# Four graph layers on one core: layers 1 to 4 weigh unprojected features, and the projections move behind the weighted sums

## The chip, the core and the metric

The program runs on one NeuronCore of a Trainium2 chip. The metric is the device time of one execution in microseconds (us); lower is better. All data is float32. Products between large operands are made of three float32r matmuls of a high and a low part each (hi by hi, hi by lo, lo by hi); the small projections are plain float32 matmuls.

## The reference

N = 3327 nodes with D = 256 features, one dense adjacency `adj` of N by N with few entries that are not zero. Each layer starts from `h = relu(layernorm(x))`, and its result is added to `x`.

```python
# layer 0
head = (adj > 0) / norm;  inc = adj + head;  x += (inc @ h) / inc.sum(-1)
# layer 1
attn_a = sigmoid([adj @ h, h] @ Wa.T + ba);  attn_b = sigmoid([adj @ h, h] @ Wb.T + bb)
g = h @ W_sa
e = where(adj != 0, exp(-leaky_relu(g @ a_left + (g @ a_right).T)), 0)
x += sigmoid(attn_a * ((e / e.sum(1)) @ g) + attn_b * (adj @ (h @ W_gcnb) + b_gcnb))
# layer 2
q, k, v = h @ Wq.T + bq, h @ Wk.T + bk, h @ Wv.T + bv
x += softmax(q @ k.T / 16 + 2 * adj) @ v
# layers 3 and 4, l = 0, 1, on h = relu(layernorm(x))
Wh, Ws = split(h @ W_stack[l])
h = leaky_relu((softmax(Wh @ Ws.T) * adj) @ Wh + h)
# end
out = x + h
```

## The kernel before

Nodes are padded to 26 blocks of 128. Layer 0 works row block by row block: DVE, ACT and POOL make the weights of a block, PE turns them in pieces of 512 columns (L746) and multiplies them with `values`, the high and low parts of h (L756, L759).

Layers 1 to 4 work on nine groups of columns, eight of three blocks (384 columns) and one of two (256). A group is passed in 13 steps, and each step takes two blocks of neighbours: the weights of a step are tiles of 128 by 2 by 384, transposed, so that they can be the moving operand. The accumulated result of a group, `out_t`, has features on partitions; `turn_out` (L1010) turns it back with two transposes of 128 columns a block (L1018), and two small products with ones give the sum of the weights (L1024).

- **Layer 1.** `prep_1` (PE L800, ACT L1178, DVE L1640) projects all 26 blocks of h, which lies turned in `ht_1`: L806 spreads `left` over the columns, L812 gives 256 projected values, `right` and the gates' share in 259 columns. The projected values go as high and low parts into `values2`, which lies in the place of `keys`; plain h goes into `values`. Then come 117 steps, with twelve products of the adjacency with `values` and twelve of the attention weights with `values2` each (L830, L832, L834). Per group, `mix` (L838), `turn_att` (L857) and `turn_h_1` (L871) make the result; the last group's part of these is put between the units of the next projection (`ONE_TAIL_PE`, after units 0, 1 and 5).
- **Layers 2 to 4.** `prep` (PE L924, ACT L1300, DVE L1784) makes keys (L933) and values (L939) of all 26 blocks, from turned features that SP has staged (`stage_ht`, L612). `query` (L944) projects a group's queries. Scores run 18 steps (`LEAD`) ahead of the products of weights and values: `scores` (L956, lines 967 to 969) fills one of three banks in turn, ACT (layers 3 and 4) or DVE (layer 2) moves them into a ring of 19 slots, DVE takes the maximum. `turn_tops` and `spread_tops` (L986) turn the maximum of a group, POOL or DVE subtracts it (L2101, L1873), ACT takes the exponential, DVE weighs and adds up in layers 3 and 4, ACT makes the high part (L1376), POOL the low part (L2093), and `multiply` (L989, lines 1002 to 1006) consumes them.

In what follows the first 18 steps of a layer, with scores alone, are its **lead**; the last 18, with products of weights and values alone, its **drain**. Every engine runs a list written out by hand, in order, and waits on semaphores: a wait holds back all that stands behind it on its engine. All transfers are issued by SP, in its own order.

```python
LEAD = 18
RING = 19
ADJ_RING = 3
POOL_SUBTRACTS = [t < PAIRS - LEAD + 4 or t % 3 == 0 for t in range(PAIRS)]
```

Of the kernel before, what the change touches and what calls it, by code (L numbers as in the profile page):

```python
# [20 lines left out]
P = 128  # L21
# [73 lines left out]
UNITS = sum(DC + -(-nb // 2) for nb in GB)  # L95
STORES = {2: 3, 3: 2, 4: 1}


def each(value):
# [4 lines left out]
    "wts_in": {2: 32, 3: 16, 4: 16}, "wq_in": {2: 32}, "wts_set": {2: 1}, "ht_staged": each(16 * (GROUPS - 2)), "ht_rest": each(16), "ht_in": each(16 * GROUPS),  # L104
    "base_in": each(16 * GROUPS), "extra_in": {4: 16 * GROUPS}, "adj_in": each(16 * PAIRS // ADJ_RING),
    "stored": {n: 16 * GROUPS * stores for n, stores in STORES.items()},
    "prep_mm": each(UNITS), "prep_hi": each(UNITS), "prep_lo": each(UNITS),
# [27 lines left out]
def turn_order(n):  # L135
# [18 lines left out]
    order += [("out", GROUPS - 1, k) for k in range(GB[-1])]  # L154
    if n < 4:
        order += [("h", GROUPS - 1, k) for k in range(GB[-1])]
# [5 lines left out]
TURN_OF = {n: {use: t for t, use in enumerate(TURN_ORDER[n])} for n in (2, 3, 4)}  # L162

# [60 lines left out]
def graph_layers(nc, x, adj, adj_t, adj_t_end, eye, low_pad, w_sa, a_sa, w_gcnb, b_gcnb, gate_w, gate_b, w_q, w_k, w_v, b_q, b_k,  # L224
                 b_v, w_stack, out):
    with ExitStack() as ctx:
# [16 lines left out]
        values = sb("values", [P, NB, 2, D], F32R)  # L243
        keys = sb("keys", [P, DC, 2, NP], F32R)

        values2 = keys[:].rearrange("p a b n -> p (a b n)").rearrange("p (j s d) -> p j s d", s=2, d=D)
# [70 lines left out]
        ht_1 = rows[:].rearrange("p k n -> p (k n)").rearrange("p (b c n) -> p b c n", c=DC, n=P)  # L317
# [31 lines left out]
        x_mid = [dram(f"x_mid{n}", (NB, P, D)) for n in range(4)]  # L349
        h_mid = [dram(f"h_mid{n}", (NB, P, D)) for n in range(3)]  # L350
# [28 lines left out]
        for n in range(1):  # L379
# [7 lines left out]
            "wts_in", "wts_set", "chain", "raw_hi", "left_mm", "left_out", "prep_mm", "prep_hi", "prep_lo",  # L387
            "logit", "exp_done", "adj_hi", "adj_lo", "att_hi", "att", "att_lo", "type_mm", "att_mm", "summed",
# [6 lines left out]
        late_sems = {name: sem(f"late_{name}") for name in PER_LAYER if name not in ("adj_in", "ht_rest")}  # L395
        late_sems["adj_in"] = [sem(f"late_adj_in{k}") for k in range(ADJ_RING)]
        late_sems["ht_rest"] = [sem(f"late_ht_rest{k}") for k in range(2)]
        layers = {n: Layer(n, late_sems) for n in (2, 3, 4)}
# [20 lines left out]
        left_ps = ps[:, 7, 0:MAXW]  # L419
# [11 lines left out]
        def staged(n, g):  # L431

            if n == 2 and g < GROUPS - 2:
                return stage_2[:, g]
            if n == 2:
                part = left_row[:, (g - GROUPS + 2) * 2 * MAXW:(g - GROUPS + 3) * 2 * MAXW]
                return part.rearrange("p (b c n) -> p b c n", c=DC, n=P)
# [1779 lines left out]
```

## Time and profile before

| | us |
|---|---|
| median of 3 runs | 2807.61 |
| lowest and highest | 2807.38, 2807.71 |
| the profiled execution, its own time | 2808.25 |
| its span | 2806.5 |

| engine | busy us | share of the span | instructions |
|---|---|---|---|
| PE | 2646.0 | 94% | 15160 |
| PE weight loads | 2491.0 | 89% | 15160 |
| DVE | 2033.5 | 72% | 3868 |
| POOL | 1917.4 | 68% | 1270 |
| ACT | 1552.9 | 55% | 2827 |

The span runs from the first to the last instruction; the program's own time is 1.75 us more. A float32 matmul leaves two records on PE, a transpose or a float32r matmul one. The duration of a PE record includes its way through the array, so records overlap; what one costs is the distance between the starts of neighbours. The mean granted clock of TensorE over the span is 0.992 of full speed.

### The profile page before, as it was taken

To read this page: it belongs to the slowest core of one execution; us is meant where nothing else is said; L and a number is where in the kernel's file an instruction comes from. 1 tells how busy PE (TensorE), PEld (TensorE's weight loads), DVE (VectorE), ACT (ScalarE), POOL (GpSimd) and SP (SyncE) were. 2 spreads that over 40 slices of the span, in tenths; PEclk is the share of its full clock that TensorE was granted. 3 is DMA by queue.
4 is the path that set the end of the run, shared out by engine and by line. 5 is a ranking of instruction groups with operands and counts; after the bars stand their busy time and mean duration, and the time that the engine had idled before them with its cause. 6 is when DMAs were issued, how large, how long until landed. Compare 5 with 4: busy or idle time off the path is not lost. (4 is left out here: it accounts for less than half of the span.)

```text
span 2806.5 us, 43574 instructions
## 1 busy us (share of the span) xinstructions
PE 2646.0 (94%) x15160; PEld 2491.0 (89%) x15160; DVE 2033.5 (72%) x3868; ACT 1552.9 (55%) x2827; POOL 1917.4 (68%) x1270
## 2 busy tenths in 40 slices
PE   3999988999999999999999899999999899999997
PEld 3777777999999978999999789999999689999996
DVE  7888885787777858777777647666677456766676
ACT  4777755566666642444444545656666345556564
POOL 4555533888788823878888707777778228878897
PEclk9999998999999999999999999999999999999999
DMA  4444443233333414334333213333334313333333
GB/s 162 155 157 160 149 157 121 91 102 104 106 108 101 124 58 142 96 113 133 109 123 94 97 44 96 107 108 107 108 107 134 116 46 102 107 114 115 115 108 105
DMA packets 176187, 315.90 MB, mean 113 GB/s; under 512 B 13792, under 2 KB 115552, under 8 KB 172640
## 3 DMA queue, kind: packets, MB, share of 16 engines
q1 hardware_dynamic: 175968, 313.13, 35.6%
q8 instruction: 120, 1.97, 0.3%
q14 instruction: 99, 0.81, 0.1%
HBM read 275.59 MB, written 37.49 MB: 112 GB/s over the span
## 5 line engine op out<-in xcount | busy, mean ns | idle before, releaser
L2093 POOL TENSOR_TENSOR wts_lo<-ring,wts_hi 128x768 fp32r<-128x768 f32 (+1 forms) x351 | 631.2, 1799 | 256.0 <-ACT wts_hi L1376 255.3
L2101 POOL TENSOR_TENSOR ring<-ring,top_m 128x768 f32<-128x768 f32 (+1 forms) x321 | 587.3, 1830 | 242.6 <-ACT top_m L1365 242.6
L1002 PE MATMUL ps<-wts_hi,values 128*128 128x384 f32 (+1 forms) x1404 | 489.0, 348 | 26.9 <-POOL wts_lo L2093 23.8
L1376 ACT ACTIVATE wts_hi<-ring 128x768 fp32r<-128x768 f32 (+1 forms) x351 | 288.1, 821 | 386.4 <-PE ps L1006 375.0
L967 PE MATMUL ps<-q_hi,keys 128*128 128x384 f32 (+1 forms) x1404 | 477.9, 340 | 10.0 <-DVE q_lo L1818 4.7
L1004 PE MATMUL ps<-wts_lo,values 128*128 128x384 f32 (+1 forms) x1404 | 469.4, 334 | 0.0
L1006 PE MATMUL ps<-wts_hi,values 128*128 128x384 f32 (+1 forms) x1404 | 469.1, 334 | 0.0
L968 PE MATMUL ps<-q_lo,keys 128*128 128x384 f32 (+1 forms) x1404 | 467.0, 333 | 0.0
L969 PE MATMUL ps<-q_hi,keys 128*128 128x384 f32 (+1 forms) x1404 | 466.9, 333 | 0.0
L1854 DVE TENSOR_TENSOR ps<-ps,ring 128x384 f32<-128x384 f32 (+1 forms) x648 | 354.9, 548 | 58.6 <-ACT ring L1345 23.7
L1881 DVE TENSOR_TENSOR ring<-ps,adj_ring 128x768 f32<-128x768 f32 (+1 forms) x234 | 216.2, 924 | 151.3 <-ACT ps L1356 146.1
L1345 ACT ACTIVATE ring<-ps 128x384 f32<-128x384 f32 (+1 forms) x450 | 214.6, 478 | 182.1 <-PE ps L969 182.1
L1002 PEld LDWEIGHTS ps<-wts_hi,values 128*128 128x128 f32 x1404 | 266.4, 190 | 41.7 <-POOL wts_lo L2093 32.2
L967 PEld LDWEIGHTS ps<-q_hi,keys 128*128 128x128 f32 x1404 | 264.0, 188 | 17.4 <-DVE q_lo L1818 7.1
L1004 PEld LDWEIGHTS ps<-wts_lo,values 128*128 128x128 f32 x1404 | 266.5, 190 | 5.4
L2045 POOL TENSOR_TENSOR adj_lo<-adj,adj_hi 128x768 fp32r<-128x768 f32 (+1 forms) x117 | 208.8, 1785 | 88.2 <-ACT adj_hi L1218 87.1
L1006 PEld LDWEIGHTS ps<-wts_hi,values 128*128 128x128 f32 x1404 | 266.4, 190 | 0.0
L968 PEld LDWEIGHTS ps<-q_lo,keys 128*128 128x128 f32 x1404 | 264.4, 188 | 0.3
L969 PEld LDWEIGHTS ps<-q_hi,keys 128*128 128x128 f32 x1404 | 264.0, 188 | 0.0
L2052 POOL TENSOR_TENSOR att_lo<-att,att_hi 128x768 fp32r<-128x768 f32 (+1 forms) x117 | 213.3, 1823 | 36.9 <-DVE att L1678 36.8
L1356 ACT ACTIVATE ps<-ring 128x768 f32<-128x768 f32 (+1 forms) x234 | 184.2, 787 | 30.8 <-DVE acc L1902 24.1
L756 PE MATMUL ps<-values,turned_hi 128*128 128x512 f32 x520 | 199.8, 417 | 0.1
(197 smaller groups left out, 5851.3 us busy)
## 6 DMA issues: line engine op xcount, KB each, us to landing
adj_ring<-in_adj_t SPq DMA_DIRECT2D x312, 384.0 KB, 3.1
adj<-in_adj_t SPq DMA_DIRECT2D x104, 384.0 KB, 3.1
row_in<-in_adj SPq DMA_DIRECT2D x26, 1024.0 KB, 5.2
row_in<-in_adj SPq DMA_DIRECT2D x26, 640.0 KB, 4.0
adj_ring<-in_adj_t_end SPq DMA_DIRECT2D x39, 256.0 KB, 3.1
ht_g<-ht_mid SPq DMA_DIRECT2D x24, 384.0 KB, 4.2
ht_mid<-hto_g SPq DMA_DIRECT2D x16, 384.0 KB, 4.8
ring<-ht_mid SPq DMA_DIRECT2D x16, 384.0 KB, 5.5
```

Of the source, the lines that this page charges most:

```text
L967: pe.matmul(bank, keys[:, i, 0, of_j], q_hi[:, i, 0:GW[g]], start=(i == 0), stop=False)
L968: pe.matmul(bank, keys[:, i, 0, of_j], q_lo[:, i, 0:GW[g]], start=False, stop=False)
L969: mm = pe.matmul(bank, keys[:, i, 1, of_j], q_hi[:, i, 0:GW[g]], start=False, stop=(i == DC - 1))
L1002: pe.matmul(bank, values[:, jb, 0, of_d], hi[:, u, 0:wide], start=(jb == 0), stop=False, skip_group_check=True)
L1004: pe.matmul(bank, values[:, jb, 0, of_d], lo[:, u, 0:wide], start=False, stop=False, skip_group_check=True)
L1006: mm = pe.matmul(bank, values[:, jb, 1, of_d], hi[:, u, 0:wide], start=False, stop=(jb == NB - 1), skip_group_check=True)
L1345: act.activation(slot_of(q)[:, u], bank[:, 0:GW[q // STEPS]], ACT.Copy).then_inc(s["evac"], 1)
L1376: act.activation(wts_hi[:, t % 2, :, 0:GW[t // STEPS]], slot_of(t), ACT.Copy).then_inc(s["hi_done"], 1)
L1854: dve.tensor_tensor(so_far, so_far, scores, ALU.max).then_inc(s["top"], 1)
L1881: dve.tensor_tensor(slot_of(t), e_ps[:, :, 0:GW[t // STEPS]], adj_ring[:, t % ADJ_RING, :, 0:GW[t // STEPS]], ALU.mult)\
L2093: nc.gpsimd.tensor_tensor(wts_lo[:, t % 2, :, 0:wide], slot_of(t), wts_hi[:, t % 2, :, 0:wide].bitcast(F32), ALU.subtract)\
L2101: nc.gpsimd.tensor_tensor(slot_of(t), slot_of(t), top_m[:, None, 0:GW[g]].broadcast_to((P, 2, GW[g])), ALU.subtract).then_inc(s["subbed"], 1)
```

## The change

- **A product behind the sum.** In layers 1 to 4 the weighted sum is of plain h, and where the result was transposed it is now multiplied, in float32, by the projection: `out_t` (or `att_t`) is the stationary operand and 256 columns of weights the moving one, which turns it as well.
- **Layers 3 and 4.** Scores are h (W1 W2') h': the product W1 W2' is made in layer 0 (`both_weights`), stored, and loaded as the query weights; the keys are turned h itself. SP loads keys and values from memory, ACT makes their high parts and POOL their low parts. `prep` is gone there, and the last group of the layer before is finished inside the first steps of the next.
- **Layer 2** keeps the projection of the keys; its values are plain h, loaded and split during the lead.
- **Layer 1** splits only `values`; `right` (3 columns a block) and `left` are products of their own: `right` of four groups and `left` of two stand ahead of the steps, the rest between them. Its h is stored as well (`h_one`).

```diff
+            def both_weights():
+                pe.wait_ge(first["m_in"], 32)
+                for n in range(2):
+                    for a in range(DC):
+                        for c in range(DC):
+                            mm = pe.matmul(m_ps[:, n, a * D:(a + 1) * D], m_in[:, n, c, a * P:(a + 1) * P],
+                                           m_in[:, n, DC + c, :], start=(c == 0), stop=(c == DC - 1))
...
-            for g in range(GROUPS):
-                prep_1(g)
-                if g == 0:
-                    turn_h(phases[0], *end)
-            pe.wait_ge(first["prep_lo"], NB)
+            for g in range(4):
+                right(g)
+                if g < 2:
+                    left(g)
+            pe.wait_ge(first["right_out"], 4)
+            turn_h(phases[0], *end)
+            pe.wait_ge(first["left_out"], 2)
...
-                multiply_1(att_ps, values2, att_hi, att_lo, p, first["att_mm"])
+                multiply_1(att_ps, att_hi, att_lo, p, first["att_mm"])
+                if g == 0 and 1 <= step < GROUPS - 4 + 1:
+                    right(step + 3)
+                if step == 8 and g + 2 < GROUPS:
+                    left(g + 2)
...
-                    mm = pe.transpose(bank[:, o * P:(o + 1) * P], att_t[:, o, k * P:(k + 1) * P], ident[:])
+                    mm = pe.matmul(bank[:, 0:D], att_t[:, o, k * P:(k + 1) * P], weights[:, o, 0:D], start=(o == 0),
+                                   stop=(o == DC - 1))
...
-            ONE_TAIL_PE = {0: mix, 1: turn_att, 5: turn_h_1}
+            ONE_TAIL_PE = {1: mix, 2: turn_att, 7: turn_h_1}
...
-                    pe.transpose(bank[:, o * P:(o + 1) * P], out_t[:, o, of_k], ident[:])
+                    pe.matmul(bank[:, 0:D], out_t[:, o, of_k], weights[:, o, MIX_AT[n]:MIX_AT[n] + D], start=(o == 0),
+                              stop=(o == DC - 1), skip_group_check=True)
...
+            KEYS_AT = {0: 5, 1: 6, 3: 7, 9: 8}
+            VALUES_AT = {4: 0, 5: 1, 6: 2, 10: 3, 11: 4, 12: 5, 13: 6, 14: 7, 15: 8}
...
+                    if n > 2 and q in KEYS_AT:
+                        key_hi_part(n, KEYS_AT[q])
+                    if q in VALUES_AT:
+                        value_hi_part(n, VALUES_AT[q])
+                    if n < 4 and 0 <= p - (PAIRS - 6) < 5:
+                        key_hi_part(n + 1, p - (PAIRS - 6))
...
             def attend(n):
-                for p in range(-LEAD, PAIRS):
+                if n > 2:
+                    key_lo_part(n, 0)
+                    key_lo_part(n, 1)
+                    if n == 3:
+                        for k in range(GB[-1]):
+                            rstd_of(GROUPS - 1, k)
+                    for g in range(2, 8):
+                        key_lo_part(n, g)
+                for g in range(3):
+                    value_lo_part(n, g)
+                if n > 2:
+                    key_lo_part(n, 8)
+                value_lo_part(n, 3)
+                value_lo_part(n, 4)
+                for p in range(-4, PAIRS):
                     g, step = divmod(p, STEPS)
+                    if p < 0:
+                        value_lo_part(n, p + 9)
...
+                if 0 <= p < GROUPS - 2:
+                    value_lo_1(p + 1)
...
                 if n < 4:
                     sp.wait_ge(*s.at("stored", 16 * STORES[n] * (GROUPS - 1)))
-                    sp.wait_ge(*s.at("lo_done", PAIRS - RING + GROUPS))
-                    sp.wait_ge(*s.at("summed", PAIRS - RING + GROUPS))
-                    stage_ht(n + 1, GROUPS - 2)
+                    load_key(n + 1, GROUPS - 2)
+                    sp.wait_ge(*s.at("multiplied", PAIRS))
+                    load_values(n + 1, 0)
                 store_group(n, GROUPS - 1)
+                if n < 4:
+                    load_values(n + 1, 1)
                 sp.wait_ge(*s.at("stored", 16 * STORES[n] * GROUPS))
                 if n < 4:
-                    stage_ht(n + 1, GROUPS - 1)
+                    load_key(n + 1, GROUPS - 1)
+                    load_values(n + 1, 2)
```

`value_lo_1` on DVE subtracts with both inputs in SBUF; so do `key_lo_part` and `value_lo_part` on POOL, each a tile of 128 by 768 (the last of 128 by 512), in the same form as L2093. `load_key(n, g)` is two transfers of 192 KB in runs of 512 bytes; `load_values` has chunks of 6, 9 and 11 blocks of 128 KB.

The start of layer 3 on PE, before: the last product of layer 2, then the projection of keys (L933) and values (L939), with the last group's turned results after the first of nine groups.

```order
L1006 MATMUL ps<-wts_hi,values 128x256
L933 MATMUL ps<-ring,weights 128x384 x4
L939 MATMUL ps<-weights,ring 128x256 x6
L1018 MATMUL ps<-ident,out_t 128x128 x2
L1024 MATMUL ps<-ones,acc 128x2 x2
L1018 MATMUL ps<-ident,out_t 128x128 x2
```

And now: L1052 is the query, L1134 the product in the place of the transposes, L1141 the sums; scores follow at once.

```order
L1113 MATMUL ps<-wts_hi,values 128x256
L1052 MATMUL ps<-ht_g,weights 128x384 x4
L1134 MATMUL ps<-weights,out_t 128x256 x2
L1141 MATMUL ps<-ones,acc 128x2 x2
L1134 MATMUL ps<-weights,out_t 128x256 x2
L1141 MATMUL ps<-ones,acc 128x2 x2
```

Nine times L933 and L939 are gone from between the layers, and what stood inside them stands behind the query.

The start of layer 3 on POOL, before: L2101 subtracts the maximum, L2093 makes the low part of the weights.

```order
L2101 TENSOR_TENSOR ring<-ring,top_m 128x768 x3
L2093 TENSOR_TENSOR wts_lo<-ring,wts_hi 128x768
L2101 TENSOR_TENSOR ring<-ring,top_m 128x768
L2093 TENSOR_TENSOR wts_lo<-ring,wts_hi 128x768
L2101 TENSOR_TENSOR ring<-ring,top_m 128x768
L2093 TENSOR_TENSOR wts_lo<-ring,wts_hi 128x768
L2101 TENSOR_TENSOR ring<-ring,top_m 128x768
L2093 TENSOR_TENSOR wts_lo<-ring,wts_hi 128x768
```

And now (the first row is preceded by the low parts of two more key groups; L2262 is the subtraction, L2254 the low part of the weights).

```order
L2289 TENSOR_TENSOR keys<-keys 128x2x384 x6
L2295 TENSOR_TENSOR values<-values 128x3x256 x3
L2289 TENSOR_TENSOR keys<-keys 128x2x256
L2295 TENSOR_TENSOR values<-values 128x3x256 x3
L2262 TENSOR_TENSOR ring<-ring,top_m 128x768
L2295 TENSOR_TENSOR values<-values 128x3x256
L2262 TENSOR_TENSOR ring<-ring,top_m 128x768
L2295 TENSOR_TENSOR values<-values 128x3x256
L2262 TENSOR_TENSOR ring<-ring,top_m 128x768
L2295 TENSOR_TENSOR values<-values 128x2x256
L2254 TENSOR_TENSOR wts_lo<-ring,wts_hi 128x768
L2262 TENSOR_TENSOR ring<-ring,top_m 128x768
```

Between the first subtraction and the first low part of the weights stood two subtractions, and stand now two subtractions and three low parts of values.

The end of layer 1 on PE, before: the units of layer 2's projection with the turned h of the last group (L881) and three more pairs behind it.

```order
L939 MATMUL ps<-weights,stage 128x256 x6
L933 MATMUL ps<-stage,weights 128x384 x4
L939 MATMUL ps<-weights,stage 128x256 x6
L881 MATMUL ps<-ident,h 128x128 x4
L933 MATMUL ps<-stage,weights 128x384 x4
L939 MATMUL ps<-weights,stage 128x256 x6
L933 MATMUL ps<-left_row,weights 128x384 x4
L939 MATMUL ps<-weights,left_row 128x256 x6
L933 MATMUL ps<-left_row,weights 128x256 x4
```

And now: L965 is the product in the place of `turn_att`'s transposes, L981 the turned h.

```order
L1040 MATMUL ps<-stage,weights 128x384 x4
L965 MATMUL ps<-weights,att_t 128x256 x4
L1040 MATMUL ps<-stage,weights 128x384 x16
L1040 MATMUL ps<-left_row,weights 128x384 x4
L981 MATMUL ps<-ident,h 128x128 x4
L1040 MATMUL ps<-left_row,weights 128x256 x4
```

The turned h of the last group stood ahead of three groups' units, and stands now ahead of the last alone, whose operand is that same h, stored and loaded again.

## Rows read from the trace of the kernel before

**Rows 1.** Windows: start:end, length; busy time (count) of PE, PEld, DVE, ACT, POOL; clock, DMA share, GB/s.
```profile
412.30:460.50 48.20, 36.57 (x144) 27.83 (x143) 26.63 (x97) 26.32 (x56) 2.48 (x3) 0.89 0.52 169
460.50:998.30 537.80, 522.14 (x3048) 514.97 (x3048) 417.52 (x746) 334.39 (x565) 443.90 (x265) 0.99 0.34 103
998.30:1056.20 57.90, 52.40 (x205) 38.37 (x204) 26.90 (x62) 22.94 (x46) 4.48 (x5) 0.97 0.19 64
1056.20:1103.30 47.10, 44.78 (x240) 42.07 (x241) 40.05 (x77) 5.80 (x9) 9.23 (x6) 1.00 0.52 160
...
1602.40:1654.70 52.30, 49.76 (x201) 36.23 (x200) 22.91 (x49) 20.15 (x42) 1.09 (x2) 1.00 0.15 51
...
1700.70:2156.00 455.30, 453.58 (x2637) 443.36 (x2637) 321.11 (x475) 277.05 (x470) 365.57 (x201) 1.00 0.36 111
2156.00:2203.60 47.60, 35.94 (x231) 32.97 (x232) 29.15 (x45) 20.65 (x37) 27.60 (x20) 0.93 0.54 171
2203.60:2255.80 52.20, 49.63 (x201) 36.37 (x199) 21.20 (x41) 19.79 (x42) 0.00 (x0) 1.00 0.14 46
```

**Rows 2.** Chain that ended last, at the start of layer 3: start, length, what.
```profile
1602.51 2.58 PE ps L933 x8
1605.09 2.59 PE ps L939 x12
```

**Rows 3.** PE timeline, drain of layer 2: start, us, engine, line, operands.
```profile
1575.71 0.38 PE L1018 MATMUL ps<-ident,out_t 128*128 128x128 f32 x2
1575.93 0.51 PE L1024 MATMUL ps<-ones,acc 128*128 128x2 f32 x4
1576.29 0.36 PE L1002 MATMUL ps<-wts_hi,values 128*128 128x256 f32 x1
```

**Rows 4.** SP timeline, end of layer 0: start, time taken by issuing.
```profile
415.78 3.52 SPq L507 DMA_DIRECT2D values<-h_mid  x1
428.49 0.33 SPq L529 DMA_DIRECT2D x_mid<-new_x  x1
...
432.15 1.89 SPq L685 DMA_DIRECT2D adj<-in_adj_t  x4
```

**Rows 5.** DMA issues between 400 and 470 us: size, us from issue to landing.
```profile
values<-h_mid SPq DMA_DIRECT2D x1, 1536.0 KB, 13.9
```

**Rows 6.** PE timeline, first product of layer 1.
```profile
460.52 0.66 PE L830 MATMUL ps<-adj_hi,values 128*128 128x384 f32 x1 [6.67 <-POOL adj_lo L2045]
```

**Rows 7.** Waits of PE between 470 and 998 us.
```profile
PE ps L868 <- DVE mixed L1723: 15.2, 8, 2.1
```

**Rows 8.** DVE timeline, drain of layer 3: one form, beside POOL and alone.
```profile
2186.12 1.55 DVE L1873 TENSOR_TENSOR ring<-ring,top_m 128x512 f32<-128x512 f32 x1
...
2188.79 0.68 DVE L1873 TENSOR_TENSOR ring<-ring,top_m 128x512 f32<-128x512 f32 x1
```

**Rows 9.** SP timeline, end of layer 1.
```profile
1034.31 0.37 SPq L694 DMA_DIRECT2D ht_mid<-hto  x1
...
1037.23 0.36 SPq L614 DMA_DIRECT2D left_row<-ht_mid  x1
```

**Rows 10.** PE timeline, first query of layer 2.
```profile
1050.66 4.27 PE L951 MATMUL ps<-ht_g,weights 128*128 128x384 f32 x8 [3.11 <-DMA ht_g<-ht_mid]
```

**Rows 11.** POOL timeline, first weights of layer 3.
```profile
1692.41 5.45 POOL L2101 TENSOR_TENSOR ring<-ring,top_m 128x768 f32<-128x768 f32 x3 [73.85 <-ACT top_m L1365]
1698.84 1.83 POOL L2093 TENSOR_TENSOR wts_lo<-ring,wts_hi 128x768 fp32r<-128x768 f32 x1 [0.98 <-ACT wts_hi L1376]
```

**Rows 12.** PE timeline, first product of weights and values in layer 3.
```profile
1700.73 0.45 PE L1002 MATMUL ps<-wts_hi,values 128*128 128x384 f32 x1 [0.21 <-POOL wts_lo L2093]
```

**Rows 13.** PE and SP in the drain of layer 3: PE row.
```profile
2198.19 0.58 PE L1002 MATMUL ps<-wts_hi,values 128*128 128x256 f32 x1 [4.98 <-POOL wts_lo L2093]
```

**Rows 14.** The same stretch, SP row.
```profile
2182.11 5.20 SPq L614 DMA_DIRECT2D ring<-ht_mid  x7
```

**Rows 15.** DMA issues of the whole run, one row.
```profile
ring<-ht_mid SPq DMA_DIRECT2D x16, 384.0 KB, 5.5
```

More of the change, by code:

```diff
@@ L92, in done_blocks @@
     return 3 * g + k + 1
-UNITS = sum(DC + -(-nb // 2) for nb in GB)
+UNITS = DC * GROUPS
 STORES = {2: 3, 3: 2, 4: 1}
+STORES_1 = 3
 def each(value):
@@ L162, with chunk_of, group_of @@
 TURN_OF = {n: {use: t for t, use in enumerate(TURN_ORDER[n])} for n in (2, 3, 4)}
+VALUE_CHUNKS = [(0, 2), (2, 5), (5, GROUPS)]
+def chunk_of(g):
+    return next(c for c, (_, end) in enumerate(VALUE_CHUNKS) if g < end)
+def group_of(block):
+    return block // 3
 def wait_past(engine, semaphore, value):
@@ L586, in _ @@
                 sp.dma_start(tile, array).then_inc(first["wts_in"], 16)
+            for i in range(2):
+                sp.dma_start(m_in[:, i], w_stack_t[i].rearrange(rows_of, p=P)).then_inc(first["m_in"], 16)
             by_chunk = (ADJ_FIRST, NCH)
@@ L907, in turn_free @@
                 t = TURN_OF[n][use]
+                if t < 3 and n == 2:
+                    return
                 if t < 3:
-                    return
+                    n, s = n - 1, layers[n - 1]
+                    before = TURN_ORDER[n]
+                    t = next(a for a in range(len(before), len(before) + 3) if a % 3 == t)
                 kind, a, b = TURN_ORDER[n][t - 3]
@@ L1039, in attend @@
                 query(n, 0)
+                if n > 2:
+                    for k in range(GB[last]):
+                        turn_out(n - 1, last, k)
                 for p in range(-LEAD, PAIRS):
@@ L1044, in attend @@
                         scores(n, q)
+                    if n > 2 and q == 3:
+                        for k in range(GB[last]):
+                            turn_new_h(n - 1, last, k)
                     if step == TOPS_AT and 0 <= g + 1 < GROUPS:
@@ L1153, in layer0 @@
                 b = 2 * half + k
+                if b == 4:
+                    act.wait_ge(first["m_mm"], 1)
+                    act.activation(m_out.rearrange("p l c n -> p l (c n)"), m_ps, ACT.Copy).then_inc(first["m_out"], 1)
                 for c in range(NCH):
@@ L1941, in attend @@
                 query_lo_part(n, 0)
+                if n > 2:
+                    for k in range(GB[-1]):
+                        result(n - 1, GROUPS - 1, k)
                 for p in range(-LEAD, PAIRS):
@@ L1944, in attend @@
                     q = p + LEAD
+                    if n == 3 and q == 1:
+                        for k in range(GB[-1]):
+                            shift(GROUPS - 1, k)
                     if n == 2 and g >= 1:
```

447 lines of the change are left out of this document (266 added, 181 removed).

## The prediction

> **What bounds the kernel now.** I read the busy shares first, then the windows with their borders at the changes of stage, then the chain that ended last, and last the timelines around each border. The windows give the frame: from the first product of layer 1 to its last PE is busy 522 of 538 us, and in the long middle of layer 3 453.6 of 455.3, while DVE, ACT and POOL have a fifth or more to spare [rows 1]. So PE's own work is the price of the middle stretches, instruction by instruction. The borders are different: 48.2 us from layer 0 to the first product of layer 1, 57.9 to the first score of layer 2, 52.3 and 52.2 to those of layers 3 and 4 [rows 1]. These are projections, with short waits in them. The drains (47.6 us, PE busy 35.9 in layer 3) wait for other engines [rows 1].
>
> **Prices on PE.** In the chain, 8 records of 384 columns take 2.58 us and 12 of 256 columns 2.59 us [rows 2]: 0.32 and 0.216 a record, two records a float32 matmul. Two transposes take 0.22, four records of two columns 0.36 [rows 3].
>
> **The product behind the sum.** Per block, two transposes (0.22) become two float32 matmuls of 256 columns (4 x 0.216 = 0.86): +0.64, 26 times in each of four layers. In layers 2 to 4 the last group's two blocks count at the borders, and three fall into the drain, where PE has gaps. 21 x 0.64 = 13.4 stay, three times: **+40.3**. In layer 1, 24 x 0.64 = 15.4, but PE waited there for the result of the block before, 15.2 us in 8 times [rows 7]; the longer product fills 0.64 of each wait: 15.4 - 5.1 = **+10.3**.
>
> **Layer 0.** W1 W2' is 8 matmuls of 256 columns, 16 records, 3.5 us on PE, once, in a stage where PE and DVE wait for each other in turn. **+3** (0 to 3.5).
>
> **Layer 1.** The first product started at 460.5, after 6.7 us of waiting for the low part of the adjacency, behind the whole projection [rows 6]. Now loads decide. The last large load is issued at 415.8 and lands 13.9 later, at 429.7 [rows 4, 5]; the last block's stores lie behind it in the queue. SP then loads the two small last pieces and the first adjacency tile, issued at 431 (it was 432.2 [rows 4]), landing some 4.5 later (between the 3.1 of the query's load [rows 10] and 5.5 [rows 15]). High part 0.8, low part 1.8 [rows 11]: first product at 439, **-21.5**. What moves between the steps: `left` of seven groups, 6 x 4 x 0.32 + 4 x 0.216 = 8.6; `right` of 14 blocks, 56 records at 0.09 = 5.0: **+13.6**. PE comes back from some 20 us of idling at half clock (0.89 was the mean of the old border [rows 1]): **+1**.
> DVE gets nine subtractions with both inputs in SBUF, among POOL's. In the drain of layer 3 one such form takes 1.55 us while POOL works and 0.68 without [rows 8]. Each costs DVE that and a wait, nine times, in steps in which DVE has little left: I take half a microsecond each, **+4** (0 to 25, the rival below).
>
> **Layer 2.** 26 blocks of values leave the projection (52 matmuls of 256 columns, 22.4 us). But the last group's turned h now stands ahead of the last unit, which needs it from memory. Counted from the first unit: eight groups of keys 8 x 2.58, `mix` 2.0, `turn_att` 1.7, a wait for DVE of 1.5: 25.8. Copy 0.9; from the store's issue to the load's 2.9 [rows 9] and 0.5 for a third store; landing 3.1 [rows 10]: 33.1, so PE waits 7 us that it did not. The last unit, at half clock, 3.4; then, as before, a load of 3.1, the query of 4.27 [rows 10] and 1.3: first score at 45.2, against 56.8. **-11.6**. The lead is DVE's (40 of 47 us busy [rows 1]); 3.3 MB of values go through the queue among the adjacency tiles it waits for: **+1** (0 to 6).
>
> **Start of the weights, layers 2 to 4.** Before the first low part of the weights POOL had three subtractions, 5.45 us from 1692.4, and could begin at 1698.8 [rows 11]; PE waited 0.2 for it [rows 12]. Now three low parts of values stand among them: 2 x 1.83 + 1.2 = 4.9, so 1702.8 in the old times, 3.9 later, with nothing else for PE to do, since it is at that product in its list. **+3.9** each in layers 3 and 4, **+3** in layer 2, where DVE is late too, and 1 each in layers 3 and 4 for the clock: 3.1 us of waiting were followed by a query of 4.27 for 8 records in place of 2.6 [rows 2, 10]. The bounds are 0, if the low parts came earlier than their place says, which the order of the list excludes, and 7.
>
> **Layers 3 and 4.** The border becomes a query (2.6), two finished blocks (2 x (0.86 + 0.36)) and 0.3: 5.3 us. The keys' low parts cover it: five groups' high parts are made in the drain. 52.3 and 52.2 against 5.3: **-47.0, -46.9**. Turned h of the last group, +0.4 each. ACT meets the high part of value group 2 at the seventh step of the lead, and its load is issued only when the last group's h is copied, at the fifth: by about 5.5 us for the load [rows 15] less three banks of scores, PE waits **+1.9** each. In the drains of layers 2 and 3 ACT gets five more instructions of 0.84 in the last steps: **+1.5** each. In layer 3's drain seven staging loads at 2182.1 [rows 14] were followed by a wait of 5.0 us at 2198.2 [rows 13], and the window's clock was 0.93 [rows 1]. They are gone, each key load has a step of its own: **-6.9**. The last two blocks at the very end: +1.3.
>
> **The sum.** Layer 0 +3; layer 1 -21.5 + 13.6 + 1 + 4 + 10.3 = +7.4; layer 2 -11.6 + 1 + 3 + 13.4 + 1.5 = +7.3; layer 3 -47.0 + 0.4 + 1.9 + 3.9 + 1 + 13.4 + 1.5 - 6.9 = -31.8; layer 4 -46.9 + 0.4 + 1.9 + 3.9 + 1 + 13.4 + 1.3 = -25.0. Together **-39**: 2808.25 becomes 2769.2, and the median, 0.6 below the profiled execution, becomes **2768.6**.
>
> **A rule beside the row.** The Trainium skill (SBUF — State Buffer, "Who interferes with whom") says that a DVE instruction with two SBUF inputs contends with a GpSimd instruction that reads SBUF, and that the later one stands still for the whole of the earlier. The row of 1.55 against 0.68 agrees; how often it happens in layer 1 no row shows. The rival below is what it would do there at its worst.
>
> **Rivals.**
> - *Every new small wait is covered.* The starts of the weights come on time because the lead shifts with them, ACT is not held by loads, DVE fits in its subtractions: -10.8 - 2 - 3.8 - 3, some 19 less: 2750. For it: POOL has nothing else in the lead. Against: its list has a fixed order. Chance 0.16.
> - *The port.* In layer 1 every one of the nine subtractions waits for a low part of POOL (1.83) and then holds POOL for its own 1.0 (0.68 x 768/512): 9 x 2.8 = 25 in place of 4: 2790. For it: POOL is busy 444 of 538 us. Against: PE starts at half clock there, which gives the others time. Chance 0.13.
> - *Slower than before.* The leads of layers 3 and 4 hang on loads that used to be done beforehand. If they come singly, at the 384 KB in 5.5 us of a staging load [rows 15], 70 KB a us, the 5.1 MB queued from the end of layer 2 need 73 us; the last values are needed 40 us in. Twice 33 late: -39 + 66, 2835. It turns slower where they land more than 19 us late in each. For it: the keys come in runs of 512 bytes. Against: the large loads at the end of layer 0 went at far more (1.5 MB with others ahead of it in 13.9 [rows 5]; 169 GB/s over the whole border [rows 1]), and layer 2's lead already moved 160 GB/s. Chance 0.06.
> - *The gain is lost at the borders*, to within 0.2%: chance 0.02.
>
> On the last but one the Trainium skill (DMA: Bandwidth & Descriptors, "Specifications") has transfers of 512 bytes at line rate; no run here shows it yet.
>
> **How the numbers follow.** Forecast 0.63, between 2757 and 2782 (the starts of weights 0 to 7, the two loads' waits 0 to 6, the first product of layer 1 four either way). With the first rival and the port case at the ends the range is **2750 to 2790**. Faster by over 0.2% (5.6 us, about what a measurement can tell from no change): 0.92; within it 0.02; slower 0.06.
>
> **What would show it.** First product of layer 1 at about 442 (with layer 0's 3); first score of layer 2 about 12 us earlier after the last product of layer 1 than before; from the last product of layers 2 and 3 to the next score 5 to 6 us; PE idle some 4 us ahead of the first product of weights and values, named to POOL's low part; a pair of 256-column matmuls every 0.86 us in the place of L1018; DVE's subtractions in layer 1's first steps longer than 1.0. No wait of 5 us in layer 3's drain. A border of layers 3 or 4 above 12 us, or steps in the middle stretches that last longer than 4.2 us plus what is added here, would make it wrong.

## The result and the profile after

The changed kernel takes 2770.0 us (median of 4 runs, 2768.1 to 2771.3) against 2807.7 (4 runs, 2807.4 to 2811.8): ratio 0.9862, 95% interval 0.9845 to 0.9879. The forecast was 2768.6, the range 2750 to 2790.

The line of busy totals (engine, busy us, share of the span, instructions):

```profile
PE 2590.9 (94%) x14928; PEld 2456.9 (89%) x14928; DVE 1983.1 (72%) x3721; ACT 1532.0 (55%) x2760; POOL 2002.2 (72%) x1315
```

PE lost 55 us of busy time and 232 instructions, POOL gained 85 us. The span fell by 38.7, from 2806.5 to 2767.8, so some 16 of PE's 55 became gaps. The starts on PE's timeline say where. The table has both kernels in us, and the difference beside the forecast's terms for the same stretch:

| stretch | before | after | measured | forecast |
|---|---|---|---|---|
| start to layer 0's last product | 412.2 | 415.4 | +3.2 | +3 |
| to the first product of layer 1 | 48.3 | 27.1 | -21.2 | -21.5 |
| layer 1's steps | 538.9 | 560.9 | +22.0 | +28.9 |
| to the first score of layer 2 | 56.8 | 46.3 | -10.5 | -11.6 |
| to its first weights product | 47.3 | 54.4 | +7.1 | +4 |
| to its last | 498.7 | 513.0 | +14.3 | +14.9 |
| to the first score of layer 3 | 52.5 | 5.2 | -47.3 | -46.6 |
| to its first weights product | 46.0 | 56.1 | +10.1 | +6.8 |
| to its last | 502.5 | 512.5 | +10.0 | +8.0 |
| to the first score of layer 4 | 52.5 | 5.2 | -47.3 | -46.5 |
| to its first weights product | 46.0 | 52.7 | +6.8 | +6.8 |
| to the end | 504.7 | 518.9 | +14.2 | +14.7 |

The windows of the same stretches (columns as in [rows 1]):

```profile
415.50:442.60 27.10, 8.54 (x61) 7.18 (x59) 5.86 (x20) 9.52 (x17) 2.51 (x3) 0.69 0.87 281
442.60:1003.50 560.90, 549.69 (x3180) 537.67 (x3181) 434.35 (x764) 342.60 (x579) 449.03 (x265) 1.00 0.34 105
1003.50:1049.80 46.30, 33.66 (x105) 20.59 (x105) 17.53 (x45) 13.53 (x27) 4.49 (x5) 0.89 0.29 97
1049.80:1104.20 54.40, 45.94 (x242) 41.98 (x242) 41.48 (x80) 12.38 (x17) 23.12 (x14) 1.00 0.64 208
...
1617.20:1622.40 5.20, 5.20 (x27) 3.93 (x26) 2.19 (x5) 2.31 (x4) 3.25 (x2) 1.00 0.49 154
1622.40:1678.50 56.10, 48.07 (x248) 45.40 (x247) 29.00 (x54) 32.36 (x62) 36.44 (x23) 0.94 0.36 116
```

Layer 1's entry is now mostly waiting: PE is busy 8.5 of 27.1 us, while the DMA engines are busy 0.87 of it. In the border of layer 3 PE has no gap; in the leads of layers 2 and 3 it has 8 us of gaps each. The timelines have them one by one (start, duration, in brackets the wait before and who ended it). Layer 1's first product waits for POOL's low part, and that for ACT, which had waited for the adjacency tile from memory:

```profile
439.71 0.84 ACT L1340 ACTIVATE adj_hi<-adj 128x768 fp32r<-128x768 f32 x1 [10.77 <-DMA adj<-in_adj_t]
442.56 0.66 PE L926 MATMUL ps<-adj_hi,values 128*128 128x384 f32 x1 [18.24 <-POOL adj_lo L2206]
```

Layer 2's border:

```profile
1029.11 0.60 PE L981 MATMUL ps<-ident,h 128*128 128x128 f32 x4
1036.96 3.63 PE L1040 MATMUL ps<-left_row,weights 128*128 128x256 f32 x8 [7.25 <-DMA left_row<-ht_mid]
1044.21 4.26 PE L1052 MATMUL ps<-ht_g,weights 128*128 128x384 f32 x8 [3.62 <-DMA ht_g<-ht_mid]
1049.80 0.44 PE L1070 MATMUL ps<-q_hi,keys 128*128 128x384 f32 x1 [1.32 <-DVE q_lo L1967]
```

The turned h leaves PE at 1029.1 and comes back at 1037.0: the 7 us that the forecast gave it. The border of layer 4, then the two waits of layer 3's lead, the second where [rows 12] had 0.21:

```profile
2191.07 2.75 PE L1052 MATMUL ps<-ht_g,weights 128*128 128x384 f32 x8
2193.65 1.03 PE L1134 MATMUL ps<-weights,out_t 128*128 128x256 f32 x4
2194.51 0.50 PE L1141 MATMUL ps<-ones,acc 128*128 128x2 f32 x4
```

```profile
1641.73 0.69 PE L1070 MATMUL ps<-q_hi,keys 128*128 128x384 f32 x1 [2.77 <-ACT ring L1478]
```

```profile
1678.45 0.53 PE L1109 MATMUL ps<-wts_hi,values 128*128 128x384 f32 x1 [3.40 <-POOL wts_lo L2254]
```

A finished block costs 0.86 for the product (2193.65 to 2194.51) where the transposes took 0.22 [rows 3]. Behind the wait of 2.77 us the records take 0.52 in place of 0.34 until 1647.7: half clock. POOL's timeline shows what the other wait, the 3.40 us, is made of, against [rows 11]: low parts of values (L2295) stand between the subtractions (L2262).

```profile
1666.24 1.84 POOL L2262 TENSOR_TENSOR ring<-ring,top_m 128x768 f32<-128x768 f32 x1 [8.79 <-ACT top_m L1503]
1668.05 1.83 POOL L2295 TENSOR_TENSOR values<-values 128x768 fp32r<-128x768 f32 x1
1669.85 1.85 POOL L2262 TENSOR_TENSOR ring<-ring,top_m 128x768 f32<-128x768 f32 x1
1671.65 1.85 POOL L2295 TENSOR_TENSOR values<-values 128x768 fp32r<-128x768 f32 x1
```

POOL had stood idle for 8.8 us right before it. The 5 us stall of layer 3's drain [rows 13] is gone: the longest wait of PE for POOL between 1660 and 2240 us is the 3.4 above.

### The profile page after: what moved, and what is told of

It reads as the page before. It is cut to its first block and busy times, and to the rows that moved or that the text cites. A ratio compares the mean times of both kernels' runs of the same rounds, so it can differ in the third digit from the quotient of the medians.

```text
span 2767.8 us, 43119 instructions
## 1 busy us (share of the span) xinstructions
PE 2590.9 (94%) x14928; PEld 2456.9 (89%) x14928; DVE 1983.1 (72%) x3721; ACT 1532.0 (55%) x2760; POOL 2002.2 (72%) x1315
## 5 line engine op out<-in xcount | busy, mean ns | idle before, releaser
L2254 POOL TENSOR_TENSOR wts_lo<-ring,wts_hi 128x768 fp32r<-128x768 f32 (+1 forms) x351 | 631.3, 1799 | 290.0 <-ACT wts_hi L1516 289.0
L2262 POOL TENSOR_TENSOR ring<-ring,top_m 128x768 f32<-128x768 f32 (+1 forms) x321 | 587.5, 1830 | 43.4 <-ACT top_m L1503 43.4
```

The costliest lines, as they stand in the source:

```text
L2254: nc.gpsimd.tensor_tensor(wts_lo[:, t % 2, :, 0:wide], slot_of(t), wts_hi[:, t % 2, :, 0:wide].bitcast(F32), ALU.subtract)\
L2262: nc.gpsimd.tensor_tensor(slot_of(t), slot_of(t), top_m[:, None, 0:GW[g]].broadcast_to((P, 2, GW[g])), ALU.subtract).then_inc(s["subbed"], 1)
```

## The experiments

Each is the changed kernel with one edit; times are medians of 4 runs, ratios against the kernel before on the same chip. Stages are read on PE's timeline of the profiled execution, as in the table above. They scatter between runs whose edits don't touch them: layer 2's steps take 511.4 to 513.9, the lead of layer 3 53 to 56. A gain in the total of less than some 10 us is within what the intervals leave open (the changed kernel's is 0.9845 to 0.9879); there the stage that the edit touches carries the reading.

**The product left out, layers 2 to 4** (the projection behind the sum isn't computed there).

```diff
-                    pe.matmul(bank[:, 0:D], out_t[:, o, of_k], weights[:, o, MIX_AT[n]:MIX_AT[n] + D], start=(o == 0),
-                              stop=(o == DC - 1), skip_group_check=True)
+                    pe.transpose(bank[:, o * P:(o + 1) * P], out_t[:, o, of_k], ident[:])
```

> The changed kernel, but in layers 2 to 4 the finished result is only transposed again (two transposes a block): the projection behind the sum is left out there. My theory prices a block at 0.64 us, 21 of 26 blocks in each of three layers on the path: 40 us less, near 2730. Rival A (more of the product is hidden in waits of PE for other engines than I counted): under 30 us less. Rival B (the product also delays DVE and ACT behind it): more than 50 us less. From the first product of weights and values to the last product layer 2 takes 513.1 us now and should take 499 to 500.

2727.6 us (ratio 0.9714, 0.9699 to 0.9728), 42 less. The steps fall by 12.5, 13.8 and 10.7 us, the two borders by 1.2 each, the tail by 1.3. In layer 4 this run has more half clock: the mean over the last 48 us of its steps is 0.86 against 0.96 in the changed kernel, so the 10.7 understates the product there. The term of 13.4 holds in layers 2 and 3, and the total of 42 rules out rivals A and B.

**The product left out, layer 1** (one of its projections isn't computed).

```diff
-                    mm = pe.matmul(bank[:, 0:D], att_t[:, o, k * P:(k + 1) * P], weights[:, o, 0:D], start=(o == 0),
-                                   stop=(o == DC - 1))
+                    mm = pe.transpose(bank[:, o * P:(o + 1) * P], att_t[:, o, k * P:(k + 1) * P], ident[:])
```

> The changed kernel, but in layer 1 the attention result is only transposed again: that one projection is left out. In the trace of the changed kernel PE waits 10.1 us in 8 times for DVE's mixed result, before the change it was 15.2 in 8. My theory (0.64 us of each of 24 products, eight of them filling the wait): the wait goes back to 15.2 and the time falls by 10.3 us. Rival A (a product stands in no wait): 15.4 us less, the wait stays at 10.1. Rival B (the products are hidden almost wholly): under 5 us less.

2766.1 us (0.9852, 0.9837 to 0.9866): only 4 less, where 10.3 were expected, and layer 1's steps 2.0. By the total rival B has it. But the waits are exactly those of the theory. First the changed kernel, then this run (total, times, longest):

```profile
PE ps L965 <- DVE mixed L1882: 10.1, 8, 1.5
```

```profile
PE ps L965 <- DVE mixed L1881: 15.2, 8, 2.1
```

So 0.64 of each of eight products had filled a wait, and by its price PE does 15.4 us less. What took most of it back is the clock. PE's timeline and two windows of this run, the clock being the third number from the end:

```profile
539.60 0.44 PE L965 MATMUL ps<-ident,att_t 128*128 128x128 f32 x2 [1.88 <-DVE mixed L1881]
...
540.59 0.38 PE L928 MATMUL ps<-adj_lo,values 128*128 128x384 f32 x1
540.77 0.52 PE L930 MATMUL ps<-adj_hi,values 128*128 128x384 f32 x1
```

```profile
530.00:540.00 10.00, 8.12 (x48) 7.77 (x47) 8.62 (x14) 3.93 (x8) 7.55 (x4) 1.00 0.25 80
540.00:550.00 10.00, 10.00 (x51) 9.97 (x50) 8.31 (x13) 6.87 (x12) 7.43 (x4) 0.83 0.24 68
```

One us behind a wait of 1.88 the records go from 0.34 to 0.52, and the window loses 0.17 of 10 us, 1.7. It happens five times in this run's layer 1 (in the ten-us windows from 540, 600, 850, 920 and 970), 8.5 us together: -10.3 + 8.5 = -1.8, of the 2.0 measured. The 10.3 itself was therefore not measured as time in this run. In the kernel before, the same wait of 1.88 us at the same place is followed by full speed, and one of 1.87 later by half:

```profile
549.35 0.44 PE L868 MATMUL ps<-ident,att_t 128*128 128x128 f32 x2 [1.88 <-DVE mixed L1723]
```

```profile
549.00:559.00 10.00, 9.65 (x56) 9.62 (x57) 9.79 (x16) 8.06 (x14) 7.42 (x4) 1.00 0.27 80
734.00:744.00 10.00, 9.24 (x45) 9.21 (x46) 8.27 (x15) 6.12 (x11) 6.51 (x4) 0.83 0.21 64
```

The changed kernel's waits of 1.5 at most are followed by no window below 0.97 between 450 and 1000 us. So shorter waits, from the longer product, did keep the clock here; why the same wait has either outcome stays open.

**POOL's values first.** The low parts 5 to 8 leave the place between the subtractions.

```diff
-            VALUES_AT = {4: 0, 5: 1, 6: 2, 10: 3, 11: 4, 12: 5, 13: 6, 14: 7, 15: 8}
+            VALUES_AT = {4: 0, 5: 1, 6: 2, 8: 3, 10: 4, 11: 5, 12: 6, 13: 7, 14: 8}
...
-                value_lo_part(n, 3)
-                value_lo_part(n, 4)
+                for g in range(3, GROUPS):
+                    value_lo_part(n, g)
...
-                    if p < 0:
-                        value_lo_part(n, p + 9)
```

> The changed kernel with POOL's low parts of value groups 5 to 8 ahead of its first subtraction (ACT makes the high parts one or two steps earlier for it). My theory: PE's wait at the first product of weights and values in layers 3 and 4 (3.40 and 3.37 us, at half clock behind it) goes to about 0.2, in layer 2 from 1.9 to about 0.2: 8 us less, up to 10 with the clock. Rival (ACT is then held by the loads of the values and delays the scores): PE's waits for ACT's ring grow by as much, no gain within 2 us.

2754.7 us (0.9814, 0.9799 to 0.9829), 15 less, where 8 to 10 were expected. PE at layer 3's first weights product:

```profile
1670.08 0.41 PE L1109 MATMUL ps<-wts_hi,values 128*128 128x384 f32 x1 [0.33 <-POOL wts_lo L2254]
```

The leads are shorter by 3.3, 5.2 and 4.3 us. The steps behind them take 511.0 and 509.2 in layers 3 and 4, 1.5 less than in the changed kernel and below every run that keeps the wait (512.5 and 509.9 or more): the half clock that followed the waits is gone with them. The three waits were 8.7 us together and some 15 came back, so a wait of 3.4 cost 5 to 6 (an estimate from these totals; the lead of layer 3 alone scatters by 3).

**The second value load first.** `load_values(n + 1, 1)` ahead of the last group's store.

```diff
                     load_values(n + 1, 0)
+                    load_values(n + 1, 1)
                 store_group(n, GROUPS - 1)
-                if n < 4:
-                    load_values(n + 1, 1)
```

> The changed kernel with the load of value groups 2 to 4 issued right behind that of groups 0 and 1, ahead of the last group's store (SP waits there for the last group's h). My theory: the waits of PE for ACT's ring in the leads of layers 3 and 4 (2.8 and 2.2 us the longest) go, each with about 1.5 us of half clock behind the longer one: 5 to 7 us less. Rival (ACT had to wait for the data's own transfer time, not for its issue): no change within 2 us.

2760.7 us (0.9835, 0.9819 to 0.9851), 9 less, where 5 to 7 were expected. ACT's wait of 4.1 us for `values` in layer 3's lead is gone, and PE's wait for ACT there is 0.7; the leads are 5.8 and 2.5 us shorter.

**Layer 2's values early.**

```diff
             stage_ht(2, GROUPS - 2)
+            sp.wait_ge(first["att_mm"], PAIRS)
+            load_values(2, 0)
+            load_values(2, 1)
...
             stage_ht(2, GROUPS - 1)
+            load_values(2, 2)
```

> The changed kernel with the 3.3 MB of layer 2's values loaded at the end of layer 1 (8 groups' worth of it while the keys are projected) and no longer among the adjacency tiles of the lead. The lead of layer 2 took 54.4 us (47.1 before the change), with three waits of DVE for adjacency tiles, 5.0 us in all, right behind the three loads. My theory (the value loads hold the adjacency tiles up): those three waits go and the lead takes 49 to 50, 4 to 5 us less in all. Rival (DVE is late for another reason, the low parts on POOL or the queries): the lead stays above 53. A second way to miss: the loads in the border delay the store and load of the last group's h, and the border of 46.3 grows.

2766.5 us (0.9856, 0.9841 to 0.9871), 3.5 less. The lead takes 50.0 in place of 54.4, the border stays (45.9). In the changed kernel DVE's waits there were

```profile
DVE ring L1989 <- DMA adj_ring<-in_adj_t: 5.0, 3, 2.1
```

and this run has none for a DMA. So the tiles were held up by the value loads, as the forecast said, but for 5 us where it took 1. The total alone would not show it.

**Layer 1's adjacency early.** The first tile is loaded when layer 0's last rows are turned, the second behind the first pieces of h (the edit, shortened).

```diff
+                    sp.wait_ge(s["turned"], steps * NB)
+                    load_adj_1(0)
                     sp.wait_ge(s["multiplied"], steps * NB)
                     load_h_piece(0)
                     load_h_piece(1)
+                    load_adj_1(1)
```

> The changed kernel with the first two adjacency tiles of layer 1 loaded as soon as layer 0 has turned its last rows (they were issued at 435.1, behind the last block's store and its reload). The first product of layer 1 stands at 442.6 after 18.2 us of waiting. My theory: nothing but that load holds it, ACT is then free for the high part at 429, and the first product comes at about 432: 10 us less, and less half clock behind it. Rival (the tile's load delays the pieces of h, or the attention weights are the next limit): first product after 438, under 4 us less.

2761.9 us (0.9837, 0.9822 to 0.9852), 8 less, where 10 were expected. First product at 432.5, 10.3 earlier behind layer 0's last product; the steps give back 2.3, of which 1.1 is one wait of PE for POOL's next low part, and the border 1.1.

**Layer 1's finish earlier.** `turn_h_1` after unit group 5; the parts of ACT and DVE that it needs move one or two groups earlier too (not shown).

```diff
-            ONE_TAIL_PE = {1: mix, 2: turn_att, 7: turn_h_1}
+            ONE_TAIL_PE = {1: mix, 2: turn_att, 5: turn_h_1}
```

> The changed kernel with the finish of layer 1's last group two units' groups earlier among the key projections (turned h after group 5 in place of group 7, the parts of DVE and ACT one to two groups earlier). PE waits 7.25 us there for the last group's h to come back from memory. My theory: the turned h starts 4.8 us earlier, the wait falls to about 2.5, first score of layer 2 some 42 us after the first key projection in place of 46.3: 4 to 5 us less. Rival (DVE and ACT can't finish the group that early, and the projections wait for them in turn): under 2 us less, with new waits of PE for the keys' low parts.

2762.3 us (0.9838, 0.9822 to 0.9855), 8 less, where 4 to 5 were expected; first score 39.4 us after the first key unit, 6.9 earlier. The wait falls to 2.25, and the last unit then takes 1.99 in place of 3.63, at full clock, which the expectation had left out.

**The last keys inside the lead.** `prep(2, 8)` moves from before the query to the fifth step of scores; its h is loaded to another place, the first query's features and tiles are loaded earlier, and ACT's copy of the query waits for the stores (the edit, shortened).

```diff
+                    if n == 2 and q == 4:
+                        prep(n, GROUPS - 1)
                     if q < PAIRS:
                         scores(n, q)
...
-                    for g in range(GROUPS):
+                    for g in range(GROUPS - 1):
                         prep(n, g)
```

> The changed kernel with the last group's keys of layer 2 projected inside the lead (ahead of the fifth step of scores), so that the query and the first scores no longer wait for the last group's h to come back from memory; the first query's features and adjacency tiles are loaded earlier for it. ACT's copy of the query still waits until that h is stored. My theory (the round trip through memory, the unit at half clock and the second load in a row make up 14 us of the border): first score of layer 2 some 33 us after the first key projection in place of 46.3, the lead 1 to 2 us longer: 11 to 13 us less. Rival (scores that start earlier meet the value loads and a lead that is DVE's): the lead grows by more than 5 us and at most 8 us stay.

2756.7 us (0.9818, 0.9803 to 0.9833), 13 less: first score after 32.5 us, the lead 1.0 longer.

**W1 W2' in pieces** of one matmul; ACT's copy of the result stands four blocks later (not shown).

```diff
-                if b == 3:
-                    both_weights()
...
+                    if 3 <= b < 7 and c >= 5:
+                        both_weights(2 * (b - 3) + c - 5)
```

> The changed kernel with the eight matmuls of W1 W2' no longer in one piece (3.6 us on PE in block 3 of layer 0) but two a block, in blocks 3 to 6, each ahead of a turn for which PE waits 0.4 to 0.7 us for DVE. My theory (PE's work in one piece can't be made up, pieces as small as the waits are hidden): 3 us less, last product of layer 0 3 us earlier. Rival (in layer 0 PE and DVE pass every delay on to each other): no change, under 1 us.

2765.7 us (0.985, 0.9836 to 0.9865), 4 less; layer 0 ends at 412.3 in place of 415.4. The whole +3 was that the eight stood in one piece.

**All seven of these edits**, from POOL's values first to the pieces of W1 W2'.

> All seven edits together on the changed kernel (POOL's value parts first, second value load first, layer 2's values early, layer 1's adjacency early, the finish of layer 1 earlier, the last keys inside the lead, W1 W2' in pieces). If the terms are independent: starts of the weights -12.7, ACT's ring -8.3, layer 2's tiles -4.4, layer 1's entry -8, layer 2's border -16, layer 0 -3.1, some 52 less than the changed kernel: 2717. Rival (they share the same slack: with earlier scores DVE or the queue of loads sets the leads): 2730 or more.

2717.9 us (0.9679, 0.9665 to 0.9694), 52 less than the changed kernel and 90 less than before. Windows of layer 1's entry, its steps, layer 2's border and lead:

```profile
413.20:430.10 16.90, 8.55 (x61) 7.20 (x59) 6.01 (x20) 9.57 (x17) 2.49 (x3) 0.77 0.94 303
430.10:993.20 563.10, 551.04 (x3181) 538.61 (x3181) 433.96 (x764) 342.42 (x579) 449.40 (x265) 0.99 0.34 109
993.20:1024.80 31.60, 28.51 (x96) 17.15 (x96) 16.55 (x43) 12.58 (x25) 4.49 (x5) 1.00 0.68 224
1024.80:1074.00 49.20, 46.87 (x250) 43.77 (x251) 40.72 (x79) 13.40 (x20) 25.25 (x15) 1.00 0.53 168
```

The terms don't simply add. The two edits that shorten layer 2's border took 6.9 and 13.8 off it alone and take 14.6 off it together, as the expectation had allowed for. In layer 3's lead two edits took off 5.2 and 5.8 alone and 9.6 together, since each cures another wait. The rest lie in stretches of their own.

**And ACT's high part of layer 1's first tile two places earlier.**

```diff
+                if p == -2:
+                    adj_hi_part(0)
```

> As the last, with ACT's high part of layer 1's first adjacency tile ahead of two value groups' high parts. In the run with early tiles that copy stood at 429.6 and the tile had been there; POOL's low part and the first product (432.4) follow it by 2.8 us. My theory: first product some 3 us earlier, of which the attention weights' own chain (second product's low part at about 433) takes back up to 1: 2 to 3 us less than the run before. Rival (the attention chain ends last): no gain, a wait of PE for POOL's low part of the attention weights in place of it.

2718.9 us (0.9686, 0.967 to 0.9702): no gain, where 2 to 3 were expected. The first product comes after 13.0 in place of 16.9 us, and the steps take 568.2 in place of 563.1: behind the first product PE now waits 0.9 for DVE's `values` at 433.0 and 3.5 for a low part of the adjacency from POOL at 442.3. The rival holds, but the wait is for the adjacency's low part and not for the attention's.

**One more DVE subtraction a step in layer 1** (added work).

```diff
+                if 0 <= p < PAIRS - 2:
+                    dve.tensor_tensor(twin_out.rearrange("p (b d) -> p b d", d=D), values[:, 0:2, 1, :].bitcast(F32),
+                                      values[:, 0:2, 0, :].bitcast(F32), ALU.subtract)
```

> The changed kernel with one more subtraction on DVE in each of 115 steps of layer 1: two inputs of 128 by 512 in SBUF, the result unused (added work), at the place where the values' low parts stand in the first steps. In the changed kernel eight of those nine subtractions have rows, seven of 0.95 or 0.68 us and one of 2.56, and PE waited for none. My theory now (at that place POOL has just finished or waits for DVE itself, so they seldom meet): a row of about 0.7 each, 80 us more of DVE's busy time, which it has to spare in layer 1 (434 of 561 us busy): the time grows by less than 6 us. The rival of the prediction (each waits for a low part of POOL, 1.83, and holds POOL for its own time): 2.5 us a step, of which DVE and POOL have about 1 and 0.6 to spare: over 100 us more.

2820.5 us (1.0048, 1.0031 to 1.0065): 50.5 more, 0.44 a step. Neither side forecast it: the theory had less than 6, the rival over 100. Groups of instructions between 460 and 990 us (busy, mean ns): the added subtraction, then POOL's low part of the attention in this run and in the changed kernel.

```profile
L1911 DVE TENSOR_TENSOR above_rows<-values 128x512 f32<-128x512 f32 x99 | 114.8, 1160 | 0.0
L2216 POOL TENSOR_TENSOR att_lo<-att,att_hi 128x768 fp32r<-128x768 f32 x99 | 225.6, 2279 | 33.2 <-DVE att L1837 33.2
```

```profile
L2213 POOL TENSOR_TENSOR att_lo<-att,att_hi 128x768 fp32r<-128x768 f32 x100 | 191.0, 1910 | 36.0 <-DVE att L1837 35.9
```

The subtraction takes 0.68 alone and 1.16 on average, POOL's low part of the attention 2.28 in place of 1.91: both pay. The timeline shows how much, meeting by meeting (this run):

```profile
711.82 0.68 DVE L1911 TENSOR_TENSOR above_rows<-values 128x512 f32<-128x512 f32 x1
711.98 2.23 POOL L2216 TENSOR_TENSOR att_lo<-att,att_hi 128x768 fp32r<-128x768 f32 x1 [0.46 <-DVE att L1837]
714.17 1.85 POOL L2209 TENSOR_TENSOR adj_lo<-adj,adj_hi 128x768 fp32r<-128x768 f32 x1
715.33 1.25 DVE L1911 TENSOR_TENSOR above_rows<-values 128x512 f32<-128x512 f32 x1
...
723.14 1.86 POOL L2209 TENSOR_TENSOR adj_lo<-adj,adj_hi 128x768 fp32r<-128x768 f32 x1 [0.78 <-ACT adj_hi L1340]
723.37 2.18 DVE L1911 TENSOR_TENSOR above_rows<-values 128x512 f32<-128x512 f32 x1
```

At 715.33 POOL's instruction has 0.69 us left, and the subtraction takes 1.25; at 723.37 it has 1.63 left, and the subtraction takes 2.18. Of the 115 subtractions 72 start while an instruction of POOL runs, and each takes what POOL has left plus 0.54 to 0.56; the other 43 take 0.68 to 0.69. The other way round, a low part that POOL starts 0.16 us behind such a subtraction takes 2.23 in place of 1.85. So the later one stands still until the earlier is done. The Trainium skill (SBUF — State Buffer, "Who interferes with whom") has a DVE instruction with two SBUF inputs contend with a GpSimd instruction that reads SBUF; they share a port pair, and the page calls it an exclusive lock. These rows agree: the second pays the rest of the first.

DVE is busy 505 of these 530 us, so it has little left to wait with, and PE's waits inside layer 1's steps go from 10.1 us to 42.8: 22.5 for DVE, 20.3 for POOL. Four stretches of half clock of 3.4 us each come on top. Together that is some 40 of the 51 us by which layer 1's steps grow; the rest stays open.

## Why the prediction was right

- **The product behind the sum, +40.3 and +10.3.** In layers 2 to 4 it is shown by leaving it out: 42 us with borders and tail. In layer 1 the part that a wait hides is shown, by the wait going from 10.1 to 15.2; the 10.3 left over is its price less that, and the time didn't show it, because of the clock.
- **Layer 0, +3.** 3.2, and 3.1 came back with the pieces spread over PE's waits.
- **Layer 1, -21.5 and +28.9.** The loads did decide the entry (442.6 against 442; moving the first two tiles' loads moved it by 10.3). The steps are 7 us less than forecast. *The step that was mis-sized is DVE's +4 for nine subtractions*: eight of the nine rows stand at 0.95 or 0.68 us and one at 2.56, against the half microsecond more that each was given, and PE waited for none of them. The forecast's own sign, subtractions longer than 1.0, came once. But they did meet POOL: seven times its low part of the attention started 0.16 us behind the subtraction, or while it ran, and took 2.47 to 2.58 in place of 1.85 (one of them below). The contention was there, mostly on POOL's side, and layer 1 had room for it. The clock term (+1) had the wrong sign: over the first 9.5 us it was 0.80, before 0.69, 1.1 us less lost, and the kernel before had one half-clock stretch more (1.7, the window at 734). `right` cost 1.34 a step of three blocks (5.58 between the starts of two of those subtractions, against 4.24 for 24 records at 0.177), 6.3 in all, 1.3 more than its price. So `left` 8.6, `right` 6.3 and the product 10.3, less 1.1 and 1.7 of clock and a wait of 0.4 that is gone, make 22.0. "A fifth or more to spare" was read a little too well for POOL in layer 1: 444 of 538 us leave 17%.

```profile
444.28 2.56 DVE L1799 TENSOR_TENSOR values<-values 128x768 fp32r<-128x768 f32 x1
450.62 0.95 DVE L1799 TENSOR_TENSOR values<-values 128x768 fp32r<-128x768 f32 x1
450.78 2.49 POOL L2213 TENSOR_TENSOR att_lo<-att,att_hi 128x768 fp32r<-128x768 f32 x1 [0.42 <-DVE att L1837]
```

- **Layer 2's border, -11.6.** -10.5: the round trip 7.25 for 7, the unit 3.63 for 3.4, the load 3.62 for 3.1.
- **Layer 2's lead, +4.** +7.1. *The +1 (0 to 6) for value loads among the tiles was mis-sized*: 5.0 us of DVE's waits, 4.4 of them back with the loads moved.
- **Starts of the weights, +3.9 and 1 of clock.** 3.40 and 3.37 of waiting, 1.9 in layer 2, and 4.3 and 5.2 us of the leads of layers 4 and 3 with POOL's order changed. The half clock behind each wait, 3.4 us of it, lay in the steps and cost 1.7 where the sum had 1.
- **ACT behind the value load, +1.9.** 2.8 and 2.2, and in layer 3 the half clock behind the 2.8 (to 1647.7), which cost some 3 us. *The sum had no clock here*, and its lead is 3.3 us above the forecast.
- **Borders of layers 3 and 4, -47.** -47.3 each, without a gap on PE.
- **The stall, -6.9.** It is gone: PE's longest wait for POOL in layer 3's drain is 1.6. Of the 6.9 the prediction works out 5.0; the rest it leaves to the window's clock without a sum. Layer 3's steps are 2.0 above their terms, and 1.9 to 3.1 in the other runs that keep the wait ahead of them; 1.7 of it is the half clock at their start, which the forecast had put, as 1, into the lead.

Of the rivals, "every new small wait is covered" is out by the waits of 3.4, 2.8 and 2.2. The port cost PE nothing in the changed kernel, though its mechanism is real, as the last run shows, and the slack is thin: a subtraction of 0.68 us more in each step costs 0.44 a step. The slower case is out: the late value loads of layers 3 and 4 cost 2.8 and 2.2 us, not 33, and the profile has the keys' loads of 192 KB landing after 4.0 us in the median of 32. The Trainium skill (DMA: Bandwidth & Descriptors, "Specifications") has transfers of 512 bytes at line rate; no run here took the keys' rate by itself.

That the sum came within 0.1% is in part luck: 7 too much in layer 1 and 6 too little in the leads of layers 2 and 3 cancel.

## What to carry to other kernels

When a long projection between stages goes, look at what it had covered: round trips through memory, loads behind them in one queue, and the order of the helpers' work. Here these came to some 50 us, more than the change gained, and moving loads and helper instructions by a few places, with no new arithmetic, had them back. On an engine that waits for its neighbour in every step, put added work in single instructions at the waits, as with W1 W2' here: in one piece it cost 3, in eight nothing. And price a wait with its clock: 3.4 us cost 5 or more.

## What the runs showed of the hardware

- The same wait of 1.88 us on PE was once followed by full speed and once, about 1 us later, by half clock that lost 1.7 us. Five such stretches swallowed 8 of 10 us saved. A small saving on PE that lengthens waits can be mostly lost.
- Eight records of 256 columns of the last key unit took 3.63 us after a wait of 7.25, and 1.99 after one of 2.25.
- Of a subtraction with both inputs in SBUF on DVE and one on POOL, the later stands still until the earlier is done: 72 on DVE (0.68 alone) took what POOL had left plus 0.55, up to 2.35; POOL's low part (1.85 alone) took 2.23 started 0.16 us behind one of 0.68, and 2.47 to 2.50 behind one of 0.95.
